# The causal mask of the self-attention scores: sixteen 32 by 32 tiles of the array in place of four full matmuls

### What is the reference?

```python
q = (hidden_states @ q_w.T + q_b).reshape(b, s, H, HEAD_DIM)   # H = 16 heads of 16
k = hidden_states @ k_w.T + k_b                                # one k and one v for all heads
scores = jnp.einsum('bqhd,bkd->bhqk', q, k) / HEAD_DIM ** 0.5
scores = jnp.where(causal[None, None], -jnp.inf, scores)       # causal: k after q
attn = jax.nn.softmax(scores, axis=-1)
out = jnp.einsum('bhqk,bkd->bqhd', attn, v).reshape(b, s, H * HEAD_DIM)
return out @ o_w.T + o_b
```

### Which lines change?

`mask_q` becomes one 128 x 128 mask. Sixteen DMAs on SyncE copy its four 32-row pieces into `mask_s`, so that every row group of 32 partitions holds all four pieces side by side (8 KB a copy, 128 KB in all). In `scores`, each of four row groups i times four column groups q makes a matmul of a 32 x 32 identity by one piece, repeated four times along the row by a zero step: 32 x 512 into partitions 32q to 32q + 31 of bank i. The waits for the exponentials, for `max_done` and for `mT_out` now all stand ahead of the first of the sixteen. The first batch waits for the sixteen copies too, and `built` counts six.

```diff
--- before.py
+++ after.py
@@ -104,7 +104,8 @@
     wT_done, wT_out, turned, trig_done = (sem(n) for n in ("wT_done", "wT_out", "turned", "trig_done"))
     permuted = sem("permuted")
     turned_row = sem("turned_row")
-    g["ready"] = {"built": built, "consts": consts, "wT_out": wT_out, "permuted": permuted,
+    mask_built, mask_in = sem("mask_built"), sem("mask_in")
+    g["ready"] = {"built": built, "mask_in": mask_in, "consts": consts, "wT_out": wT_out, "permuted": permuted,
                   "wb_in": wb_in, "trig_done": trig_done}
     early.close()
 
@@ -121,6 +122,11 @@
         sp.dma_start(g["ob"][:, 0, :], io["o_b"].rearrange("(a n) -> a n", a=1).partition_broadcast(P)).then_inc(ob_in, 16)
         sp.dma_start(g["ob"][:, 1, :], io["bout"].rearrange("(a n) -> a n", a=1).partition_broadcast(P)).then_inc(ob_in, 16)
 
+        sp.wait_ge(mask_built, 1)
+        for r in range(4):
+            for c in range(4):
+                sp.dma_start(g["mask_s"][32 * r:32 * r + 32, c, :], g["mask_q"][32 * c:32 * c + 32, :]).then_inc(mask_in, 16)
+
     def scalar(act):
         act.wait_ge(cleared, 2)
         act.dma_start(bias_row[:, 0:D], io["q_b"].rearrange("(a n) -> a n", a=1)).then_inc(row_in, 16)
@@ -150,13 +156,13 @@
                                     pattern=[[-1, P]], channel_multiplier=1).then_inc(built, 1)
 
         nc.gpsimd.affine_select(out=g["mask_q"][:], in_=g["mask_q"][:], compare_op=ALU.is_ge, fill=MASKED, base=0,
-                                pattern=[[0, 4], [-1, P]], channel_multiplier=1).then_inc(built, 1)
+                                pattern=[[-1, P]], channel_multiplier=1).then_inc(mask_built, 1)
         pool.wait_ge(built, 1)
         nc.gpsimd.tensor_copy(identb[:], ident[:]).then_inc(built, 1)
         nc.gpsimd.memset(g["ln_eps"][:], EPS).then_inc(built, 1)
         nc.gpsimd.memset(g["zero"][:], 0.0).then_inc(built, 1)
         nc.gpsimd.memset(g["ln_pow"][:], -0.5).then_inc(built, 1)
-        pool.wait_ge(built, 7)
+        pool.wait_ge(built, 6)
 
     def vector(dve):
         nc.vector.memset(one[:], 1.0).then_inc(consts, 1)
@@ -498,16 +504,19 @@
                 return
             pe.wait_ge(stack_in[b % SL], 16 * 4 * (b // SL + 1))
             if b == 0:
-                pe.wait_ge(g["ready"]["built"], 7)
+                pe.wait_ge(g["ready"]["built"], 6)
+                pe.wait_ge(g["ready"]["mask_in"], 256)
             if there(c):
                 pe.wait_ge(exp_done, 2 * c + 1)
-            for i in range(4):
-                if i == 2:
-                    if b == 0:
-                        pe.wait_ge(g["ready"]["wT_out"], 11)
-                    need(pe, max_done, 2 * b)
-                    need(pe, mT_out, b)
-                nc.tensor.matmul(first_bank(i), g["identb"][:], g["mask_q"][:], start=True, stop=False)
+            if b == 0:
+                pe.wait_ge(g["ready"]["wT_out"], 11)
+            need(pe, max_done, 2 * b)
+            need(pe, mT_out, b)
+            for q in range(4):
+                for i in range(4):
+                    rows, part = slice(32 * i, 32 * i + 32), slice(32 * q, 32 * q + 32)
+                    nc.tensor.matmul(first_bank(i)[part, :], g["identb"][rows, rows],
+                                     g["mask_s"][rows, q, :].unsqueeze(1).broadcast_to([32, 4, P]), start=True, stop=False)
             for n in range(4):
                 for i in range(4):
                     rows = slice(32 * i, 32 * i + HD_A)
@@ -1612,7 +1621,7 @@
                 "wout": sa("wout", [P, KC, D]), "rope": sa("rope", [P, 2, NB, P]),
                 "trig": sa("trig", [P, 2, NB, 4]), "wide": sa("wide", [P, 2, 4, P]),
                 "gather": sa("gather", [P, 8 * (HD_B + 1)]),
-                "mask_q": sa("mask_q", [P, 4, P], BF16),
+                "mask_q": sa("mask_q", [P, P], BF16), "mask_s": sa("mask_s", [P, 4, P], BF16),
             })
             with ExitStack() as tmp:
                 attention(nc, io, g, tmp)
```

### Where does the old version spend its time?

One profiled execution on the slowest core, in us unless ns is written; L12 is line 12 of the kernel. 1 busy time (PEld: TensorE's weight loads), 2 busy tenths in 40 slices (PEclk: granted clock), 3 DMA queues, 4 the chain that ended last, 5 costly groups with the idle time before them and its releaser, 6 DMA issues. The chain is left out here.

```text
span 776.9 us, 18408 instructions
## 1 busy us (share of the span) xinstructions
PE 687.9 (89%) x6767; PEld 524.2 (67%) x6767; DVE 404.0 (52%) x917; ACT 301.3 (39%) x676; POOL 361.5 (47%) x451
## 2 busy tenths in 40 slices
PE   4899999876899999999857979299999999999975
PEld 4667776545788878877632867267777777777864
DVE  3544553335456656665348799642222222222998
ACT  1355555331244454445417423023333333333422
POOL 3347644333112122120026545547777777775634
PEclk9889999889689999999958999779999999999999
DMA  6000000001111111211026950113333333333921
GB/s 193 12 11 11 9 10 12 10 12 29 23 31 27 32 31 29 36 28 24 3 89 197 251 131 1 42 49 107 101 105 102 103 102 103 102 103 123 349 98 35
DMA packets 48789, 55.73 MB, mean 72 GB/s; under 512 B 7694, under 2 KB 43008, under 8 KB 48704
## 3 DMA queue, kind: packets, MB, share of 16 engines
q1 hardware_dynamic: 38356, 33.03, 16.0%
q0 software_dynamic: 7584, 20.72, 8.2%
q10 hardware_dynamic: 2764, 0.80, 0.5%
HBM read 34.34 MB, written 14.55 MB: 63 GB/s over the span
## 5 line engine op out<-in xcount | busy, mean ns | idle before, releaser
L1554 PE MATMUL s<-wx,routed_out 128*128 x316 | 108.7, 467 | 1.0 <-ACT routed_out L1257 1.0
L1425 DVE TENSOR_TENSOR routed_out<-s,routed_out 128x176 f32<-128x176 f32 x79 | 27.0, 342 | 141.5 <-ACT routed_out L1262 141.5
L1189 POOL DMA_INDIRECT slot_rows<-stage,dest x79 | 78.3, 991 | 34.6 <-issue 19.2
L726 ACT ACTIVATE b_pt<-s 128x1024 f32<-128x1024 f32 x64 | 63.5, 1020 | 77.7 <-PE s L778 77.7
L1155 POOL DMA_INDIRECT routed_in<-normed_rows,token x79 | 77.9, 986 | 31.3 <-issue 20.3
L1573 PE MATMUL last<-wx,routed_out 88*128 x316 | 81.5, 380 | 0.6 <-DVE routed_out L1430 0.6
L708 DVE TENSOR_REDUCE b_mx<-s 128x8 f32<-128x1024 f32 x32 | 39.2, 1224 | 72.0 <-PE s L823 72.0
L1554 PEld LDWEIGHTS s<-wx,routed_out 128*128 128x128 f32 x316 | 54.9, 194 | 18.8 <-issue 2.4
L1438 DVE SCALAR_TENSOR_TENSOR x_sb<-wx,share,x_sb 128x256 f32<-128x256 f32 x64 | 51.8, 827 | 11.5 <-DMA wx<-slot_rows 9.7
L1573 PEld LDWEIGHTS last<-wx,routed_out 88*128 88x128 f32 x316 | 53.7, 190 | 5.7 <-issue 1.4
L1163 POOL TENSOR_TENSOR h_full<-h_full,silu_gate 128x512 f32<-128x512 f32 (+1 forms) x24 | 31.8, 1323 | 53.8 <-ACT h_full L1233 53.8
(11 more groups left out here) (265 smaller groups left out, 1582.7 us busy)
## 6 DMA issues: line engine op xcount, KB each, us to landing
wx<-slot_rows SPq DMA_DIRECT2D x16, 512.0 KB, 9.0
b_qk<-b_rot SPq DMA_DIRECT2D x128, 32.0 KB
wx<-in_w_gate SPq DMA_DIRECT2D x4, 528.0 KB
wx<-in_w_up SPq DMA_DIRECT2D x4, 528.0 KB
wx<-in_w_down SPq DMA_DIRECT2D x4, 528.0 KB
x_sb<-in_x SPq DMA_DIRECT2D x4, 512.0 KB, 6.3
normed_rows<-stage SPq DMA_DIRECT2D x4, 512.0 KB, 3.9
out<-x_sb SPq DMA_DIRECT2D x16, 128.0 KB, 1.8
```

The costliest lines, as they stand in the source:

```text
L726: nc.scalar.activation(pt[:, c % 2, u].rearrange("p h q -> p (h q)"), s2[:, u].rearrange("p a n -> p (a n)"), ACT.Exp, scale=HD_B ** -0.5) ...
L1189: nc.gpsimd.indirect_dma_start(out=slot_rows[:, :], out_offset=bass.IndirectOffsetOnAxis(ap=dest[:, n:n + 1].bitcast(U32), axis=0), in_=ys ...
L1554: last = nc.tensor.matmul(s2[:, n % 2, 0, 0:2 * FE], xT[:, n % 2, P * k:P * k + P], wx[:, bass.ds(e, 1), 2 * FE * k:2 * FE * k + 2 * FE].r ...
```

### How long did it take before?

| | |
|---|---|
| median of 3 runs | 780.75 us (773.55 to 782.1) |
| profiled execution, its span (the page gives no other time for it) | 776.9 us |
| TensorE (PE) busy | 687.9 us, 89% |
| VectorE (DVE), ScalarE (ACT), GpSimd (POOL) busy | 404.0, 301.3, 361.5 us |
| the 64 mask matmuls (L510): first and last start | 25.1 and 156.1 us |

### What did the forecast say?

TensorE was taken to bound self-attention from 47 to 146 us. Terms of 3.4, 2.2, 0.5, 0, 0.5 and 0.8 sum to 7.4 us, taking the median 780.75 to 773.3 us, range 766.5 to 780.

### Faster or slower?

The edit saved 1.0% of the run time.

The changed kernel takes **772.2 us** (median of 6 runs, 766.7 to 780.5) beside 781.4 us (6 runs, 773.6 to 786.2) for the kernel before: a ratio of 0.9895 [0.9853, 0.9936], 1% less. The forecast was 773.3. A second comparison of the same two kernels gave 775.0 (12 runs) beside 779.8 (17 runs), 0.9937 [0.9897, 0.9976]. The two intervals overlap: together they allow a gain of 0.2 to 1.5%, and both hold 0.6 to 1.0%. The ratios, and the fit by clock further down, leave out runs more than 1.5% above the fastest of their kernel.

A forecast was written before the change was run, and what follows sets the result against it.

The forecast's parts named there:

- The block: Mask matmuls in self-attention, first tile to first score matmul: 0.43 us, down from 0.96 in steps with tables.
- the third rival: Mask tiles' loads run one by one: 2.0 us a block, 798 us; at 62 ns per matmul, some 785; chance 0.06.
- steps 1 to 8: Eight self-attention mask blocks, each 0.96 us before and 0.53 after with a shape change: 3.4 us less.
- steps 9 to 12: Four self-attention mask blocks, each going from 0.97 to 0.43 us: 2.2 us less.
- first block: Mask block at 25.09 us, still waiting for a copy of q: 0.5 us less.
- third, from the end of the turned maxima: Third mask block, at 40.34 us at the lower clock, about 1.8 us shortened to 0.75: counted as 0.5 less.
- the last: Last mask block, 154.93 to 156.46 us, mostly at the lower clock: 1.53 to 0.75, 0.8 us less.
- the second: Second mask block, at 32.13 us, all sixteen tiles now awaiting the maxima's copy: nothing gained, perhaps 0.1 us lost.
- Issue-bound tiles: Mask tiles start 30 ns apart: block 0.78 us, gain 2.5 us, 778.2 us; chance 0.10.
- loads in series: Mask tiles' sixteen loads go one by one: block 2.0 us, total 798 us; chance 0.06.
- Columns in turn: Mask tiles of one row group can't stream together: four rounds, block 1.0 us, total 782.3 us; chance 0.06.
- the sign that I had named for the clock or cross-attention: Sign of a wrong forecast: self-attention ends 7 us earlier but the whole span does not.

The follow-up runs named there:

- by bank: Changed kernel with its sixteen tiles ordered bank by bank and the wait for the turned maxima back ahead of the third bank; 775.3 us, one run.
- no mask: Changed kernel without any mask on the first scores (copies, their wait and the sixteen tiles removed); 766.3 us, 0.9834 of the kernel before.
- columns alone: Changed kernel with sixteen tiles of 128 rows by 32 columns, bank by bank, in place of 32 by 32; 779.9 us, one run.
- after again: The changed kernel once more, unaltered; 775.0 us, 0.9937 of the kernel before.
- merged wait alone: Kernel before with its four full mask matmuls, only the waits moved ahead of all of them; 787.7 us, one run.
- tiles of 64: Changed kernel with eight 64 by 64 tiles, four at a time, in place of sixteen; 779.7 us, 0.9995 of the kernel before.
- fillers: Changed kernel with thirty matmuls whose results nobody reads, in TensorE's waits of the first cross-attention steps; 768.0 us, 0.9854 of the kernel before.

### Why was the prediction right?

- **The block** was forecast at 0.43 us, from the first tile to the first score matmul, and took 0.365 and 0.369. Of my terms the 0.31 from the last start to the scores held to the hundredth (49.403 to 49.718). What was too large was the spread: 3.4 and 3.6 ns from tile to tile, not 6.7. The 0.024 for the first load does not show in steps with tables; in the others 0.022 of it does, ahead of the first tile. The Trainium skill, TensorE: Matmul & The Clock Gate, Part 3: Packing small matmuls — row/col tiling, has concurrent tiles start about 4 ns apart; the trace agrees, with 3.4 and 3.6. The 25 ns that I estimated from TensorEngine Tiling (Array Packing), Instruction Overhead, of the Trainium skill are not seen, nor are the 62 ns of the third rival.
- **The steps** became shorter by 0.49 and 0.58 us (8.69 to 8.20, 8.21 to 7.63), forecast 0.43 and 0.54. The change of the array's shape on the way in, counted against steps with tables, is the 0.09 by which they gain less.
- **Term by term**, measured against forecast: steps 1 to 8, 8 x 0.49 = 3.9 (3.4); steps 9 to 12, 2.3 (2.2); first block 0.97 - 0.37 = 0.6 (0.5); third, from the end of the turned maxima to the scores, 3.6 before and 2.7 now, 0.9 (0.5); the last, 1.53 - 0.58 = 0.95 (0.8). For the second, 0 was forecast; the traces can't price it, since the clock differed there, but splitting the wait gained next to nothing there. Sum 8.7 (7.4), and the last scores do start 8.4 us earlier (156.46 to 148.07), 7.5 in the second profile; the early and the last blocks also hang on where the clock falls. The mechanism was right and most terms a little small.
- **The merged wait** cost 0.03 to 0.04 us in the second and third blocks, where up to 0.24 was allowed for in the third, since the tiles that a split lets run early are so short; with the old masks it cost some 0.8 in the second, by the estimate above. In later steps it costs nothing; the **copies** took 0.64 us each where 0.83 was allowed for, and delayed nothing.
- **The rivals.** Issue-bound tiles and loads in series would have spread the starts over 0.45 us and more; they lie within 0.055. Columns in turn did not come, and the kernel that forces it has nearly the loss that was worked out for it.
- **To the end.** Of 8.0 us at the first mark 0.9 reach the end of the profiled execution, which is the sign that I had named for the clock or cross-attention: in this execution my step from 776.9 to 769.5 did not hold. It was the clock: between the marks the same matmuls took 3.9 us more with 10.2 us more at 1.2 GHz. Whether the change itself brings that about is open. Between the two marks the profiled executions of before, by bank, no mask and columns alone have 20.5 us at the lower level and take 46.7 to 46.9 us, those of after, after again, merged wait alone and tiles of 64 have 30.7 to 34.1 and take 49.9 to 50.7; neither the new mask (by bank has it) nor the merged wait (no mask and columns alone have it) goes with the long ones by itself. But the three profiled executions that have tiles and merged wait together, without fillers, are all long, so the two together may do it. What decides between them was not settled. At equal clock the gain is 7.1 ± 1.0, the forecast 7.4; in the plain means of the same runs, at 0.931 against 0.934, it is 5.8.
- **Luck.** That the first median lies 1.1 us from the forecast is in part luck: its six runs reach from 766.7 to 780.5, and the second comparison gave 775.0.
- **A slip:** I took the span, 776.9, for the profiled execution's time. In the runs after it the time is 1.8 us above the span (777.8 and 776.0), so the profiled execution lay some 2 us below the median, not 3.85. The forecast, from the median, did not hang on it.

### What carries over to other kernels?

A matmul that only spreads a small block over several PSUM banks is worth splitting along the rows of the array, not only along its columns: four row groups stream into four banks at once, and the gain can be composed from rows of other tiled matmuls in the same trace. First ask whether the operation is needed at all: leaving it out gained 6 us more than making it 2.6 times as fast (the row maxima then run over all keys, which serves while no masked score lies far above the others). And where the clock moves a kernel by more than the edit does, compare at equal clock as well as by medians, follow the lead from mark to mark, and look at the waits of the matmul engine: filling them with matmuls that nobody reads was worth about as much as the edit.

### What did the runs show of the hardware?

- Sixteen 32 by 32 tiles started 3.4 to 3.6 ns apart, with sixteen loads of 87 ns overlapped; eight tiles of 64 by 64 took one stream of 0.2 us more, sixteen of 128 by 32 three more.
- The mean clock of the kernel before varied from 0.920 to 0.944 between runs, and its time by 10.6 us with it (29 runs).
- A wait of 3.0 or 3.3 us at the same place in the program was followed by 1.2 GHz for 13.7 us in one execution and for 30.7 in another. With fillers in it, which left 0.44 and 0.24 us of idle time, the whole stretch had 13.7 us at the lower level, in two pieces of 6.8; in the kernel without a mask, with the same fillers and the same 0.44 and 0.24 us, it had 23.9 in one piece.
